# State-space stage of a layered transformer kernel: taps and part of the read products on other engines

## What was changed

- The projection is done once on TensorE. ScalarE makes the first tap with the bias out of PSUM, VectorE adds the other three taps (`scalar_tensor_tensor` with the projection in PSUM), and ScalarE applies Silu. The packed tap weights shrink to one column per tap and block, and the four scaled copies of the weights are gone.
- Of the 16 states of each half, 5 (n = 2, 5, 8, 11, 14) have their read product on GpSimd. C for them comes by a DMA that broadcasts the row over the partitions, so they have no spread on TensorE; their sum is placed up to three units later.
- `inp` and `state` have three buffers in place of two.
- The order of the lead is changed: gates are made early, PSUM is used in pairs of banks, and the softplus of the second channel block and of the second batch is done within the loop. The load of the next sublayer's weights is issued after the third unit's B load in place of ahead of the stage.

The diff, cut:

```diff
+    by_pool = lambda m: m % NSTATE % 3 == 2
+    pool_before = lambda m: sum(by_pool(x) for x in range(m))
+    dve_before = lambda m: m - pool_before(m)
...
             for m in range(UNITS):
                 b, k, n = where(m)
+                if m == B_SLOTS:
+                    load(sp)
+                    store_rows(1)
...
+                sp.dma_start(b_slots[m % B_SLOTS], row(b, n)).then_inc(s_b[m % B_SLOTS], 16)
+                if by_pool(m):
+                    x = pool_before(m)
+                    if x >= C_SLOTS:
+                        sp.wait_ge(s_rdp, x - C_SLOTS + 1)
+                    sp.dma_start(c_slots[x % C_SLOTS], row(b, NSTATE + n)).then_inc(s_cl[x % C_SLOTS], 16)
...
         @block.tensor
-                for back in range(NCONV):
-                    skip = back if g == 0 else 0
-                    ins = nc.tensor.matmul(bank[:, skip:GRP], tap_w[:, NCONV - 1 - back, k * P:(k + 1) * P],
-                                           c.ht[:, at + skip - back:at + GRP - back], start=back == 0, stop=back == NCONV - 1)
+            def in_proj(what, half, b):
+                for g in range(GB):
+                    at = b * SEQ + g * GRP
+                    ins = nc.tensor.matmul(c.bank(2 * PAIR[what] + g), w["in_w"][:, half * P:(half + 1) * P], c.ht[:, at:at + GRP], start=True, stop=True)
+                ins.then_inc(s_pp, 1)
...
+            def total_pool(m):
+                pe.wait_ge(s_rdp, pool_before(m) + 1)
+                for g in range(GB):
+                    ins = nc.tensor.matmul(c.bank(SUM_BANK + g), c.ident, read_pool[:, g * GRP:(g + 1) * GRP], start=False, stop=False)
+                ins.then_inc(s_sump, 1)
...
             for m in range(UNITS):
                 b, k, n = where(m)
-                spread(m)
+                if not by_pool(m):
+                    spread(m)
...
-                if m:
+                if m and n == 0 and by_pool(m - 2):
+                    total_pool(m - 2)
+                if m and not by_pool(m - 1):
                     total(m - 1)
+                if n >= LATE and by_pool(m - LATE):
+                    total_pool(m - LATE)
...
         @block.scalar
-                nc.scalar.activation(u[b][:, k, g * GRP:(g + 1) * GRP], arrived(("conv", b, i)), ACT.Silu, bias=w["conv_b"][:, k:k + 1]).then_inc(s_eva, 1)
+            def first_tap(b, k):
+                act.wait_ge(s_pp, done_at["raw", b, k])
+                nc.scalar.activation(u[b][:, k, :], pair(PAIR["raw", b, k]), ACT.Identity, scale=tap(k, NCONV - 1), bias=w["conv_b"][:, k:k + 1]).then_inc(s_pre, 1)
+
+            def silu_u(b, k):
+                act.wait_ge(s_conv, NC_ * b + k + 1)
+                nc.scalar.activation(u[b][:, k, :], u[b][:, k, :], ACT.Silu).then_inc(s_u, 1)
...
         @block.gpsimd
+            def read_out(m):
+                x = pool_before(m)
+                pool.wait_ge(s_st, m + 1)
+                pool.wait_ge(s_cl[x % C_SLOTS], 16 * (x // C_SLOTS + 1))
+                if x:
+                    pool.wait_ge(s_sump, x)
+                nc.gpsimd.tensor_tensor(read_pool, state[:, m % DEPTH, :], c_slots[x % C_SLOTS], ALU.mult).then_inc(s_rdp, 1)
+
+            for m in range(UNITS):
+                scan_input(m)
+                if m >= 2 and by_pool(m - 2):
+                    read_out(m - 2)
...
         @block.vector
-            for t in range(NCONV):
-                nc.vector.tensor_tensor(tap_w[:, t, :], w["in_w"][:, 0:NC_ * P], w["conv_w"][:, t * NC_ * P:(t + 1) * NC_ * P], ALU.mult).then_inc(s_tap, 1)
+            def other_taps(b, k):
+                x, src = u[b][:, k, :], pair(PAIR["raw", b, k])
+                dve.wait_ge(s_pre, NC_ * b + k + 1)
+                for back in range(1, NCONV):
+                    ins = nc.vector.scalar_tensor_tensor(out=x[:, back:], in0=src[:, 0:SEQ - back], scalar=tap(k, NCONV - 1 - back), in1=x[:, back:],
+                                                         op0=ALU.mult, op1=ALU.add)
...
-                read_out(m)
+                if not by_pool(m):
+                    read_out(m)
...
                 if m == 1:
+                    softplus(0, 1)
+                if m == 3:
+                    minus_abs(1, 0)
+                if m == 4:
+                    minus_abs(1, 1)
+                if m == 14:
                     softplus(1, 0)
-                if m == 3:
+                if m == 17:
                     softplus(1, 1)
```

More of the change, by code:

```diff
@@ L201, in mamba_stage @@
     UNITS = HALVES * NSTATE
-    LEAD_BANKS, SUM_BANK, DECAY_BANK, C_BANK = 8, 0, 2, 6
-    B_SLOTS = 3
+    SUM_BANK, DECAY_BANKS, C_BANK = 0, (2, 4), 6
+    B_SLOTS, C_SLOTS, DEPTH, LATE = 3, 2, 3, 3
     free = [x[:, i:i + NC_ * SEQ] for x, start in zip(c.regions, c.mamba_free) for i in range(start, x.shape[1] - NC_ * SEQ + 1, NC_ * SEQ)]
@@ L207, in mamba_stage @@
     u, gate, delta, du = room[0:2], room[2:4], room[4:6], room[6:8]
-    tap_w = cv.take(NCONV, NC_ * P)
     skip_d = cv.take(NC_, P)
     proj = [cv.take(SEQ) for _ in range(ALL_BATCH)]
-    inp, state = cv.take(2, SEQ), cv.take(2, SEQ)
-    e_of = [cv.take(NC_, SEQ) for _ in range(ALL_BATCH)]
-    log_of = cv.take(2, SEQ)
+    inp, state = cv.take(DEPTH, SEQ), cv.take(DEPTH, SEQ)
+    e_of, log_of, series = cv.take(NC_, SEQ), cv.take(NC_, SEQ), cv.take(NC_, SEQ)
     spare = [flat(x)[:, i * SEQ:(i + 1) * SEQ] for x in (c.a, c.nb) for i in range(2)]
-    b_slots, series = spare[0:B_SLOTS], [spare[B_SLOTS], cv.take(SEQ)]
+    b_slots, c_slots = spare[0:B_SLOTS], [spare[B_SLOTS], cv.take(SEQ)]
     read = c.prod.rearrange("p (a b) -> p a b", a=2)
+    read_pool = cv.take(SEQ)
     A = NC_ * NSTATE
@@ L221, in mamba_stage @@
     ROOT = float(np.sqrt(3.0))
[L222 to L235, removed]
+    pair = lambda i: c.psum[:, 2 * i:2 * i + 2, :].rearrange("p a b -> p (a b)")
@@ new lines, in mamba_stage @@
+    decay = [c.psum[:, x:x + 2, :].rearrange("p a b -> p (a b)") for x in DECAY_BANKS]
+    c_all = pair(C_BANK // 2)
+    tap = lambda k, t: w["conv_w"][:, k * NCONV + t:k * NCONV + t + 1]
+    by_pool = lambda m: m % NSTATE % 3 == 2
+    pool_before = lambda m: sum(by_pool(x) for x in range(m))
+    dve_before = lambda m: m - pool_before(m)
+    LEAD = [("raw", 0, 0), ("raw", 0, 1), ("gate", 0, 0), ("gate", 0, 1), ("raw", 1, 0), ("gate", 1, 0), ("gate", 1, 1), ("raw", 1, 1),
+            ("proj", 0, 0), ("dt", 0, 0), ("dt", 0, 1), ("proj", 1, 0), ("dt", 1, 0), ("dt", 1, 1)]
@@ new lines, in mamba_stage @@
+    PAIR = dict(zip(LEAD, [0, 1, 2, 3, 0, 2, 3, 1, 2, 3, 0, 1, 2, 3]))
+    done_at = {what: n + 1 for n, what in enumerate(LEAD)}
+    names = ("dve skip_ready dt_bias a_exp a_ready lead_product first_tap conv_ready u_ready gate_ready proj_ready step_ready abs_ready exp_ready log_ready "
+             "delta_ready du_ready rows_stored b_loaded_0 b_loaded_1 b_loaded_2 c_loaded_0 c_loaded_1 c_spread decay_ready input_ready state_ready "
+             "read_ready read_pool_ready read_summed read_pool_summed y_ready out_proj out_added")
@@ L236, in mamba_stage @@
     with c.stage("mamba", names) as (block, sems):
-        (s_dve, s_tap, s_skip, s_db, s_ae, s_a, s_pp, s_eva, s_evd, s_abs, s_exp, s_log, s_dt, s_du,
-         s_rows, s_b0, s_b1, s_b2, s_c, s_dec, s_inp, s_st, s_rd, s_sum, s_y, s_out, s_add) = sems
-        s_b = [s_b0, s_b1, s_b2]
+        (s_dve, s_skip, s_db, s_ae, s_a, s_pp, s_pre, s_conv, s_u, s_gate, s_proj, s_z, s_abs, s_exp, s_log,
+         s_dt, s_du, s_rows, s_b0, s_b1, s_b2, s_c0, s_c1, s_c, s_dec, s_inp, s_st,
+         s_rd, s_rdp, s_sum, s_sump, s_y, s_out, s_add) = sems
@@ L241, in where @@
+        s_b, s_cl = [s_b0, s_b1, s_b2], [s_c0, s_c1]
         def where(m):
@@ L246, in _, with store_rows @@
             c.clear(sp)
[L247 to L251, removed]
+            def store_rows(b):
+                sp.wait_ge(s_proj, GB * (b + 1))
+                sp.dma_start(c.dram_bc[b * BC:(b + 1) * BC, :], proj[b][0:BC, :]).then_inc(s_rows, 16)
@@ L252, in _, with row @@
+            def row(b, r):
+                return bass.AP(c.dram_bc.tensor, (b * BC + r) * SEQ, [[0, P], [1, SEQ]])
+            store_rows(0)
+            sp.wait_ge(s_rows, 16)
             for m in range(UNITS):
                 b, k, n = where(m)
+                if m == B_SLOTS:
+                    load(sp)
+                    store_rows(1)
+                if m == NC_ * NSTATE:
+                    sp.wait_ge(s_rows, 16 * ALL_BATCH)
                 if m >= B_SLOTS:
                     sp.wait_ge(s_inp, m - B_SLOTS + 1)
-                row = bass.AP(c.dram_b.tensor, (b * NSTATE + n) * SEQ, [[0, P], [1, SEQ]])
@@ L277, in project @@
[L277 to L282, removed]
-                ins.then_inc(s_pp, 1)
[L285 to L290, removed]
@@ new lines, in raw, with gate_block, project @@
+            def raw(b, k):
+                in_proj(("raw", b, k), k, b)
+            def gate_block(b, k):
+                in_proj(("gate", b, k), NC_ + k, b)
```

(194 more changed lines are left out.)

38 lines of the change are left out of this document (4 added, 34 removed).

## The program it belongs to

```python
xz = hidden_states @ in_proj_w.T
x, z = jnp.split(xz, 2, axis=-1)
xc = conv_general_dilated(x^T, conv_w, padding=[(3, 0)], feature_group_count=256) + conv_b   # 4 causal taps a channel
u = silu(xc)^T
dt_low, Bp, Cp = jnp.split(u @ x_proj_w.T, [8, 24], axis=-1)
delta = softplus(dt_low @ dt_proj_w.T + dt_proj_b + dt_proj_b)
dA  = exp(delta * -exp(A_log))          # per position, channel and state
dBu = delta * Bp * u
state = dA * state + dBu                # over the positions
y = sum_n state[..., n] * Cp[..., n]
y = (y + u * D) * silu(z)
return y @ out_proj_w.T
```

## Baseline

| what | value |
|---|---|
| median of 3 runs | 1522.0 us (1514.85 to 1702.07) |
| the profiled execution's time | 1517.07 us |
| its span, slowest core (core 2) | 1515.3 us |
| granted TensorE clock of that core, mean | 0.805 |
| PE busy | 1230.0 us (81%) |
| DVE busy | 831.1 us (55%) |
| ACT busy | 488.6 us (32%) |
| POOL busy | 255.2 us (17%) |

### Its profile

The page is one execution under the profiler, slowest core; times in us unless marked ns, Lnnn a source line. Parts: engine busy times, 40 slices in busy tenths (PEclk is TensorE's granted clock), DMA queues, the critical chain, the costliest instruction groups (busy, mean ns, idle before and its releaser), DMA issues. The chain is left out here.

```text
span 1515.3 us, 15994 instructions; the slowest of 8 cores (1497.4 to 1515.3 us)
## 1 busy us (share of the span) xinstructions
PE 1230.0 (81%) x5622; PEld 624.8 (41%) x5627; DVE 831.1 (55%) x1815; ACT 488.6 (32%) x703; POOL 255.2 (17%) x172
## 2 busy tenths in 40 slices
PE   3949999999666977978658998699838998568997
PEld 2312334333425655645323443476613443322446
DVE  2177887888677632715656770422356771435304
ACT  2281222222311222123303555433312556221233
POOL 0034664654000521610200000000020000000000
PEclk9966999999757878978856999799955999755558
DMA  3032444442400000001350100000260100031000
GB/s 109 11 90 69 139 125 125 125 125 83 138 0 31 1 0 1 1 1 40 132 120 1 34 2 2 8 0 1 103 169 4 33 2 2 3 75 30 1 1 4
DMA packets 21134, 73.47 MB, mean 48 GB/s; under 512 B 4830, under 2 KB 9310, under 8 KB 18718
## 3 DMA queue, kind: packets, MB, share of 16 engines
q1 hardware_dynamic: 21054, 72.45, 17.0%
HBM read 67.58 MB, written 4.39 MB: 47 GB/s over the span
## 5 line engine op out<-in xcount | busy, mean ns | idle before, releaser
L1223 DVE TENSOR_REDUCE small<-psum 128x1 f32<-128x512 f32 (+3 forms) x384 | 193.8, 551 | 96.6 <-PE psum L1111 65.5
L304 PE MATMUL psum<-scratch,constants 32*128 32x512 f32 x256 | 134.2, 645 | 24.2 <-DVE products L505 24.2
L498 DVE TENSOR_TENSOR_SCAN scratch<-psum,scratch 128x1024 f32<-128x1024 f32 x64 | 146.0, 2282 | 0.0
L409 ACT ACTIVATE psum<-weights,small 128x1024 f32<-128x1024 f32 x64 | 71.5, 1118 | 193.1 <-DVE scratch L498 193.1
L318 PE MATMUL psum<-products,constants 128*128 128x512 f32 x256 | 133.7, 647 | 0.0
L448 POOL TENSOR_TENSOR scratch<-scratch,normed 128x1024 f32<-128x1024 f32 x43 | 103.3, 2404 | 172.6 <-DVE scratch L523 92.1
L1933 PEld LDWEIGHTS psum<-weights,scratch 128*128 128x128 f32 x960 | 120.1, 201 | 23.3 <-issue 17.2
L1933 PE MATMUL psum<-weights,scratch 128*128 128x128 f32 x960 | 124.8, 286 | 1.3 <-DVE expert_weights L1854 0.5
L1111 PE MATMUL psum<-weights 72*128 72x512 bf16 (+3 forms) x192 | 70.7, 426 | 50.3 <-DMA weights<-q_parts 45.5
L2021 DVE SCALAR_TENSOR_TENSOR x_stream<-psum,expert_weights,x_stream 128x128 f32<-128x128 f32 x192 | 54.0, 343 | 98.8 <-PE psum L1933 87.3
L1978 ACT ACTIVATE scratch<-psum,weights 128x512 f32<-128x512 f32 x96 | 66.0, 687 | 109.4 <-PE psum L1918 109.4
(11 more groups left out here) (340 smaller groups left out, 1944.4 us busy)
## 6 DMA issues: line engine op xcount, KB each, us to landing
normed<-b_rows SPq DMA_DIRECT2D x43, 512.0 KB, 4.4
normed_again<-b_rows SPq DMA_DIRECT2D x21, 512.0 KB, 4.3
weights<-in_retention SPq DMA_DIRECT2D x1, 5068.5 KB, 19.6
weights<-in_gated_layer SPq DMA_DIRECT2D x1, 5036.5 KB, 16.3
weights<-k_parts SPq DMA_DIRECT2D x24, 192.0 KB
weights<-in_wide_experts SPq DMA_DIRECT2D x1, 4193.0 KB, 14.6
k_parts<-scratch SPq DMA_DIRECT2D x18, 128.0 KB, 2.4
weights<-q_parts SPq DMA_DIRECT2D x12, 192.0 KB
```

Of the source, the lines that this page charges most:

```text
L304: ins = nc.tensor.matmul(c.bank(C_BANK + g), c.ident[0:BC, NSTATE + n:NSTATE + n + 1].to_broadcast([BC, P]), proj[b][0:BC, g * GRP:(g + 1) ...
L409: nc.scalar.activation(decay[m % 2], delta[b][:, k, :], ACT.Exp, scale=neg_a[:, k, n:n + 1]).then_inc(s_dec, 1)
L498: nc.vector.tensor_tensor_scan(state[:, m % 2, :], decay[m % 2], inp[:, m % 2, :], 0.0, ALU.mult, ALU.add).then_inc(s_st, 1)
L1223: nc.vector.tensor_reduce(dst, bank[:, 0:hi - lo], AX.X, ALU.max, negate=True).then_inc(s_max, 1)
```

## Expected

The prediction took TensorE at full clock to set the state loop's pace, with VectorE and GpSimd nearly equal after the change. From 1522 us it took 31 for the lead and 26 for the loop: 1465 us, range 1438 to 1498.

## Timing with the edit

New time over old: 1.0095, so slower.

The changed kernel takes 1533.18 us (median of 5 runs), against 1522.0 us before. Some executions of each kernel show the cores of a die at a lower granted clock and take longer; the ratios, and the times called comparable, leave them out. The ratio is 1.0095, with a 95% interval of 1.0067 to 1.0124: slower by about 1%, clearly so, though less than 2%. The profiled execution took 1530.89 us, with a span of 1529.1 us on its slowest core. The mean granted clock of the slowest core is 0.772, where it was 0.805.

The account below looks back on a forecast made before the run.

Parts of the forecast that it names:

- The lead: Ahead of the loop: fewer tap matmuls and half the softplus chain gone; first scan at 70 us, not 101.32, 31 us gained.
- Prices of the operations: In the state loop: VectorE 2.28 + 1.22 us per unit, GpSimd 2.37 us per product.
- The clock in the lead: Second half of the lead and start of the loop at half clock (0.50 in 106 to 111), about as long afterwards.
- The loop: State loop at full clock: TensorE needs 51.6 us per 16 units, not 61.1; 26 us gained after giving back 12.
- The amount of work: TensorE's work in the state loop: 27 parts of 1.91 us per 16 units, 51.6 us in place of 61.1.
- The other side: State loop: TensorE, with gaps, granted 0.50 for half of it, 310 us not 249; about 1525 us; slower 0.04.
- The 12 us given back for softplus and waits: State loop: 12 us off TensorE's 38 us gain, for waits between engines and softplus work on a VectorE without slack.
- the 38 us that TensorE's work alone allowed: State loop: TensorE's bound, 9.5 us less per 16 units, worth 38 us over 64 units.

## Review

### Why the prediction was wrong

The forecast was 1465 us (1438 to 1498), faster by over 2% with a chance of 0.84. The kernel became 0.95% slower (ratio 1.0095, 1.0067 to 1.0124), 1533 us against 1522.

The main cause: in the new order of TensorE's loop two spreads of C follow each other once in three units, and with one pair of banks for C the second waits 1.37 us for VectorE's read product. Behind such a gap the granted clock falls from full to 0.50 and stays there for some microseconds. A group of three units takes 13.95 us. With one sum of each group moved between the two spreads, all instructions the same, it takes 9.36 us, and the kernel 1470.1 us (0.971 of before, 0.9665 to 0.9754).

Point by point:

- The lead. Forecast: taps and part of the softplus leave the lead, first scan at 70 us and not 101, 31 us gained. Measured: 65.9 against 100.3 us as medians of the cores, 34 us. Right.
- Prices of the operations. Forecast: scan 2.28 us, read product 1.22, product on GpSimd 2.37. Measured: 2.28, 1.22, and 2.34 to 2.42. Right. GpSimd and the broadcast loads of C did not hold up the loop: with the sum moved, GpSimd was busy 80 us of 100 in place of 60, and the loop was faster.
- The clock in the lead. The forecast read 0.50 in 106 to 111 us as "the second half of the lead and the start of the loop". The lead ran at 0.89 in 60 to 75 us and 0.94 in 75 to 90, and at 0.50 only from 88 us on. Only the assumption that this stretch stays as long hangs on it.
- The loop. Forecast: TensorE needs 27 parts of 1.91 us for 16 units, 3.22 us a unit, and 26 us are gained after 12 have been given back for waits. Measured: 4.65 us a unit, and 47 us lost between first scan and stage end. This is the step that failed. It counted how much work TensorE has and took this for the pace, at full clock. The stretch from first scan to stage end was 283 us before, so the forecast meant 257; it was 330, and 265 with the sum of each group moved. So 65 of the 73 us that were missed come with the order. It didn't lay the new order of spreads and sums beside the wait of each spread for the read product before it. In the kernel before, a sum stood between any two spreads in a row of units, and hid that wait. That was readable from the diff: where a unit's product goes to GpSimd, its sum comes later, and nothing stands between the two spreads that follow.
- The amount of work was right for the loop that had been in mind: with the sum moved, a group takes 9.36 us (3.12 a unit), and the whole kernel 1470 us, 5 above the forecast. That the total comes so near is in part luck, as the term for waits was too small.
- The other side. The forecast named the mechanism, a half clock because of gaps in TensorE's work, with 1525 us, and gave only 0.04 to slower by over 2% and 0.12 to no change. Its sum was 8 us off, from 310 us of loop against 249, where 249 agrees with the 275 us from the first scan to the end of the last one before, less the 26; its chance was too small. The condition was checkable ahead of the run, from the order of waits, and was left as a matter of luck.
- The 12 us given back for softplus and waits. With all read products back on VectorE but the new lead and order, the stage ended 15 us earlier than before, not 34: some 18 us more went into the loop. The trace of that kernel shows TensorE idle for 4.70 and 6.18 us behind the two softplus blocks of the second batch, and the clock at 0.50 from 180 to 200 us. So this term looks too small as well: with the sum moved the loop gained 18 us, 20 less than the 38 us that TensorE's work alone allowed. The cause, idle time beside the softplus work and the clock behind it, is read from the trace; it was not isolated in a run of its own.

What tells the gap from its rivals: adding work to TensorE (products with zeros between the two spreads) made the stage 35 us shorter than the changed one; and putting 20 such gaps into the kernel before, with nothing else changed, took it from 1514.5 us (the median on that chip) to 1618.7 in the one comparable execution, where the gaps by themselves are worth 27 us.

One thing is left open. A gap of that length does not bring the clock down wherever it stands. In the changed kernel's trace, all 128 gaps of 1.37 to 1.47 us between two spreads at full clock (16 on each core) were followed by a fall within 4 us. In the kernel before, the 16 gaps of 1.38 us behind the last sum of a set of 16 units, ahead of the product that starts the next set's sums, stand at full clock too, and none was followed by a fall. Nor was any of their 16 counterparts in the changed kernel. Every run that had the gap had two spreads in a row around it, and the runs that filled it put work between them. So the order is shown to be the cause; what the wait and what the two spreads in a row each add to it was not separated.

The stages behind, whose instructions are the same in all kernels, took between 1121 and 1134 us (medians of the cores). The cores were longer there when they spent more time at 0.50 or at 0.81; what sets that was not looked into.

### What to carry to other kernels

When work is taken off an engine that had been busy without a break, write out its new order beside what each item waits for, and look for two items in a row on the same buffer. A gap of 1.4 us between two spreads cost three to four times its length here (99 us for 27 us of gaps), so independent work (a late sum) belongs into such a wait, and even useless work there can pay. A gap of the same length behind the last sum of 16 units was not followed by a fall, so the clock behind a gap has to be looked up in a trace and not taken from the gap's length. Work put into the loop of VectorE has to be priced with the time that TensorE then spends at half clock behind it, not with its own time alone.

### What the runs showed of the hardware

- Gaps of 1.37 us between two spreads, mostly 12 to 26 us apart, went before a fall of the granted clock to 0.50 again and again, in two kernels (0.80 and 0.81 as the mean of 240 to 340 us: the changed kernel, and the kernel before with gaps put in). With the gap filled by a sum or by a product with zeros, it was 0.97 and 1.00.
- The length of the gap alone does not decide. In the kernel before, a gap of 1.38 us between a sum and the product that starts the next set's sums was not followed by a fall (timeline):

```profile
182.56 1.98 PE L318 MATMUL psum<-products,constants 128*128 128x512 f32 x4
185.92 1.99 PE L313 MATMUL psum<-weights,scratch 128*128 128x512 f32 x4 [1.38 <-DVE weights L513]
187.84 1.98 PE L304 MATMUL psum<-scratch,constants 32*128 32x512 f32 x4
```

and the stretch of it, with the granted clock at 1.00:

```profile
184.00:189.00 5.00, 3.62 (x9) 1.34 (x8) 4.42 (x4) 0.00 (x0) 0.82 (x1) 1.00 0.36 133
```

- Even the same gap can go either way: in the kernel with the sums moved, one gap of 1.27 us between a sum and a spread stands at 281 to 295 us on every core, and was followed by a fall on four cores (0 to 3) and by none on the other four.
- After a fall the clock did not always come back quickly: in the kernel with the new lead and all read products on VectorE it was 0.50 until 200 us, while TensorE was busy without a gap from 176.8 us on.
- In the kernel with the sums moved, two cores of one die (0 and 1) show a level between the two, off and on until 191 us. Core 1:

```profile
120.00:125.00 5.00, 5.00 (x10) 1.63 (x9) 3.79 (x3) 4.31 (x4) 5.00 (x3) 0.81 0.53 148
125.00:130.00 5.00, 5.00 (x11) 1.62 (x9) 4.00 (x2) 2.08 (x2) 2.92 (x2) 0.81 0.95 240
130.00:135.00 5.00, 5.00 (x10) 1.87 (x10) 3.65 (x3) 1.27 (x2) 5.00 (x4) 0.81 0.30 105
```

The Trainium skill names a third state of 13/16 of the clock, for a whole die, in "TensorE: Matmul & The Clock Gate", section "Seeing it yourself". The trace agrees in the level, 0.81 in three stretches in a row, but not in the extent: cores 2 and 3 of the same die show 1.00 from 115 to 120 us, and in the whole stage only full clock and 0.50.
